# The low parts of Wk's first two pieces made by VectorE in a fused attention kernel, with casts, a store, biases, low parts of h and the last masks in another order

**Profile.** How to read it: one execution, slowest core, us unless ns; L and a number is a source line. 1 busy time by engine, 2 the same in 40 slices (tenths; PEclk the granted TensorE clock), 3 DMA queues, 4 the chain that set the end, 5 groups by cost and what they waited for, 6 DMA issues and landing times.

```text
span 498.5 us, 17211 instructions
## 1 busy us (share of the span) xinstructions
PE 488.1 (98%) x5112; PEld 413.7 (83%) x5112; DVE 430.4 (86%) x2242; ACT 455.2 (91%) x1841; POOL 182.4 (37%) x273
## 2 busy tenths in 40 slices
PE   8999999999999999999999999999999999999996
PEld 7787888888888888888888888888888888888875
DVE  6589998989898898898888889889889888766797
ACT  3789999999999999999989999999999999998996
POOL 5631134334334424433433443433442433321143
PEclk9999999999999999999999999999999999999999
DMA  7656787768878768787776878767786765554432
GB/s 237 201 162 197 226 244 252 217 213 257 265 226 257 246 210 253 237 256 240 236 242 206 272 231 254 248 217 236 239 267 207 243 223 180 152 173 163 151 108 95
DMA packets 114844, 108.90 MB, mean 218 GB/s; under 512 B 12784, under 2 KB 99696, under 8 KB 114800
## 3 DMA queue, kind: packets, MB, share of 16 engines
q1 hardware_dynamic: 114800, 108.45, 69.3%
HBM read 57.28 MB, written 51.12 MB: 217 GB/s over the span
## 4 chain that ended last, share of the span: by engine, by line
PE 92%; DVE 3%; issue 2%; POOL 1%; ACT 1%; DVEq 0%; ACTq 0%; POOLq 0%
PE G_ps L1085 41%; PE S_ps L1157 20%; PE S_ps L1102 10%; PE PT_ps L1140 10%; PE PT_ps L1124 9%; DVE h_lo L847 1%; DVE probsT L935 1%; POOL w_lo L590 1%; DVE probs L901 0%; ACT h_hi L740 0%; PE G_ps L1140 0%; PE G_ps L1172 0%; POOL rstd L582 0%; PE PT_ps L1146 0%; PE S_ps L1166 0%
## 5 line engine op out<-in xcount | busy, mean ns | idle before, releaser
L668 ACT ACTIVATE probs<-probs,negmax 128x128 f32<-128x128 f32 x528 | 204.7, 397 | 0.9 <-DVE negmax L901 0.9
L901 DVE CUSTOM_DVE_ANT_0 probs<-S_ps,bias 128x128 f32<-128x128 f32 x768 | 167.0, 286 | 41.2 <-PE S_ps L1102 40.2
L1085 PE MATMUL G_ps<-h_hi,w_hi 128*128 128x512 f32 x288 | 120.6, 420 | 1.2 <-POOL w_lo L590 0.8
L1085 PE MATMUL G_ps<-h_hi,w_lo 128*128 128x512 f32 x288 | 116.2, 405 | 0.0
L1085 PE MATMUL G_ps<-h_lo,w_hi 128*128 128x512 f32 x288 | 113.1, 394 | 0.0
L689 ACT ACTIVATE probs_blocks<-probs,negmax 128x128 f32<-128x128 f32 x240 | 93.5, 391 | 16.5 <-DVE negmax L901 15.9
L668 ACT ACTIVATION_READ_ACCUMULATOR probs<-probs,negmax 128x1 f32 x528 | 103.5, 196 | 0.0
L575 POOL TENSOR_TENSOR var_eps<-meanvar,eps_col 128x1 f32<-128x1 f32 x64 | 18.9, 295 | 220.0 <-DVE meanvar L824 219.9
L602 POOL TENSOR_TENSOR w_raw<-w_raw,rinv 128x384 f32<-128x384 f32 x60 | 56.4, 939 | 60.1 <-issue 55.8
L623 POOL TENSOR_TENSOR w_raw<-w_raw,x_ring 128x384 f32<-128x384 f32 x63 | 64.6, 1025 | 19.0 <-DVE w_raw L922 10.4
L1085 PEld LDWEIGHTS G_ps<-h_hi,w_hi 128*128 128x128 f32 x288 | 54.1, 188 | 14.9 <-POOL w_lo L590 1.2
(11 more groups left out here) (73 smaller groups left out, 743.4 us busy)
## 6 DMA issues: line engine op xcount, KB each, us to landing
probs_rows<-probs_blocks SPq DMA_DIRECT2D x60, 256.0 KB, 2.2
probs_moved<-probs_rows SPq DMA_DIRECT2D x240, 64.0 KB, 2.5
out_dram<-w_raw SPq DMA_DIRECT2D x63, 192.0 KB, 2.2
x_ring<-in_x_dram SPq DMA_DIRECT2D x62, 192.0 KB, 2.8
w_raw<-out_rows SPq DMA_DIRECT2D x120, 96.0 KB, 2.5
xhat_rows<-xhat_blocks SPq DMA_DIRECT2D x28, 384.0 KB, 3.5
xhat_moved<-xhat_rows SPq DMA_DIRECT2D x112, 96.0 KB, 2.5
out_rows<-xhat SPq DMA_DIRECT2D x15, 384.0 KB, 2.3
```

Source lines behind the costliest of these rows:

```text
L668: last = nc.scalar.activation(p, p, ACT.Exp, bias=negmax[:, e, j * KC + m:j * KC + m + 1], scale=TURN, accum_out=rowsum[:, e, m * HC + j:m ...
L901: return nc.vector.tensor_tensor_reduce(probs[:, a, j, m, :], S_ps[:, j, m * N:(m + 1) * N], bias[(z.par + 1) % 2][:, z.s, :], 1.0, LARGES ...
L1085: mm = nc.tensor.matmul(G_ps[:, u % 2, :], pairs[n][0], pairs[n][1], start=(n == 0), stop=(n == len(pairs) - 1))
```

**Starting point.**

- time, median of 3 runs: 500.38 us (500.05 to 500.71)
- the profiled execution's own time: 500.26 us
- its span: 498.5 us
- TensorE matmuls busy: 488.1 us (98%)
- VectorE busy: 430.4 us (86%)
- ScalarE busy: 455.2 us (91%)
- GpSimd busy: 182.4 us (37%)
- granted TensorE clock in the table of windows, 0 to 485 us: 1.00
- TensorE busy, 50 to 460 us: 409.58 of 410.00 us
- TensorE busy, 485 to 498.5 us: 8.73 of 13.50 us

**Computes.**

```python
h = jnp.maximum(_layernorm(x, axis=-1), 0.0)
q, k, v = (_split_heads(h @ W + b) for W, b in ((Wq, bq), (Wk, bk), (Wv, bv)))
scores = jnp.einsum('bhqd,bhkd->bhqk', q, k) / jnp.sqrt(HD) + beta * adj_e
scores = jnp.where(adj_e > 0, scores, -9000000000000000.0)
probs = softmax(scores)
x = x + jnp.einsum('bhqk,bhkd->bhqd', probs, v).transpose(0, 2, 1, 3).reshape(x.shape)
```

**Modification.** For the first group, the low parts of pieces 3 and 4 are made by VectorE and no longer by GpSimd, which keeps pieces 5 and 7 there; pieces 5 and 6 are cast in the other order. The store of unit 2 goes from slot 2 into slot 1, behind the store of unit 1 and ahead of a normalisation. The biases of sequences 0 to 2 are made in slots 1, 1 and 2 and no longer in 1, 2 and 3. In group 1, the low parts of h for sequences 0 and 1 are made in slot 2 behind the mask, and no longer in slot 1 ahead of that mask. In the last group every sequence now has its four masks of m = 0 first, as before only its first sequence had, and the exponentials wait accordingly.

```diff
-SPLIT_ORDER = [0, 1, 2, 3, 4, 6, 5, 7, 8]
+SPLIT_ORDER = [0, 1, 2, 3, 4, 5, 6, 7, 8]
...
-                        self.masks = ([], [0], [1], [2])[s]
+                        self.masks = ([], [0, 1], [2], [])[s]
...
+                self.first_p = self.static and n == 0
+                self.lows, self.lows_behind = self.parts, []
+                if self.static and n == 1 and s in (1, 2):
+                    self.lows, self.lows_behind = ([], [2])[s - 1], ([], [0, 1])[s - 1]
...
         def fours_first(z):
-            return z.first_a or z.first_f
+            return z.first_a or z.F
...
-                parts = [KC + z.s if z.s < GROUP - 1 else 2 * KC + 1] * (z.static and z.groups(0) == 0)
+                parts = [KC + z.s if z.s < GROUP - 1 else 2 * KC + 1] * (z.static and z.groups(0) == 0 and z.s >= 2)
...
-                if z.static and z.e in (0, B - GROUP) and m == 1:
+                if z.static and (z.e == 0 or z.e >= B - GROUP) and m == 1:
                     act.wait_ge(masked, z.e + 1)
                 if m == 0:
-                    if z.static and z.e == B - GROUP:
-                        act.wait_ge(masked_four, 2)
+                    if z.static and z.e >= B - GROUP:
+                        act.wait_ge(masked_four, z.e - (B - GROUP) + 2)
...
                     for u in STORE_0[z.s]:
-                        store_qk(z, u)
+                        if not z.first_p:
+                            store_qk(z, u)
...
                     for u in STORE_1[z.s]:
                         store_qk(z, u)
+                    if z.first_p and z.s == 1:
+                        store_qk(z, 2)
...
                 if z.A:
                     mask(z)
+                for p in z.lows_behind:
+                    low_part(z, p)
...
                 first = z.static and z.groups(0) == 0
-                if first and z.s == 2:
-                    weights_low(2 * KC)
...
+                if first and z.s == 1:
+                    weights_low(KC + 1)
+                    for p in z.masks:
+                        mask_terms(p)
+                        mask_bias(p)
                 if first:
                     low_part(z, z.s)
+                if first and z.s == 0:
+                    weights_low(KC)
+                if first and z.s == 2:
+                    weights_low(2 * KC)
+                masks = z.masks if not (first and z.s == 1) else []
...
                 if z.T and z.P and not first:
-                    for p in z.parts:
+                    for p in z.lows:
                         low_part(z, p)
...
                     elif z.static and z.groups(0) == 0:
-                        pe.wait_ge(w_lo_pool, u)
+                        if u in (KC, KC + 1):
+                            pe.wait_ge(w_lo_dve, u - 1)
+                        else:
+                            pe.wait_ge(w_lo_pool, min(u, KC))
...
                 if z.static and z.a == 0:
-                    pe.wait_ge(w_lo_dve, KC)
-                    pe.wait_ge(w_lo_pool, 2 * KC)
+                    pe.wait_ge(w_lo_dve, KC + 2)
+                    pe.wait_ge(w_lo_pool, KC + 1)
```

More of the change, by code:

```diff
@@ L1026, in slot @@
                     statistics(q, s)
+                if first and z.s == 1:
[3 more added lines that the diff above has]
+                        mask_bias(p)
                 if first:
                     low_part(z, z.s)
+                if first and z.s == 0:
[3 more added lines that the diff above has]
+                masks = z.masks if not (first and z.s == 1) else []
                 if z.P:
                     if first or not z.stats:
-                        for p in z.masks[:1]:
+                        for p in masks[:1]:
                             mask_terms(p)
@@ L1038, in slot @@
                     transpose_probs(z)
-                for p in z.masks[1:]:
+                for p in masks[1:]:
                     mask_terms(p)
```

**Predicted.** TensorE, 98% busy over the span, was taken to bound the kernel, so gains could come only where it stands still. Gains of 0.25 + 0.79 + 0.6 (about 1.65) gave 500.38 - 1.65 + 0.05 = 498.8 us, range 498.0 to 500.2.

**After the run.** The edit hardly moved the run time (-0.32%).

| | before | after |
|---|---|---|
| time, median of 7 runs each | 500.24 us | 498.67 us (498.50 to 499.29) |
| ratio, 95% interval | | 0.9968 (0.9958 to 0.9978) |
| the profiled execution's own time | 500.26 us | 498.97 us |
| its span | 498.5 us | 497.2 us |

The changed kernel is faster by 0.32%, 1.57 us. The two profiled executions differ by 1.29 us, as the one after was itself 0.30 us over its median, so what follows first accounts for 1.3 us; the other 0.3 comes behind it.

The account below looks back on a forecast made before the run.

Parts of the forecast that it names:

- the four terms of the sum: Gains of 0.25, 0.79 and 0.6 us near the start, and 0 to 0.1 us lost in the last group.
- 0.25 at unit 4: Start: with unit 2's store ahead of normalisation, split and cast, unit 4 starts about 0.25 us sooner.
- 0.79 at unit 5: Start: piece 5's low part is there by about 20.5 us, so unit 5's 0.79 us standstill goes.
- 0.6 in group 1: Sequence 2's values wait 0.75 us for masked_one; low parts of h behind the mask release them, 0.6 kept.
- The last group: Last group: masked_one comes at the sixth mask instead of the third, holding up the values; 0 to 0.1 us lost.
- GpSimd's lighter load: Start: with two pieces fewer and an earlier cast, GpSimd has piece 5's low part by about 20.5 us.
- earlier exponentials: Last group: exponentials begin up to 0.49 us sooner, but TensorE waits for VectorE's copies of probsT, not for them.
- the strongest way to the other side: VectorE falls behind, first masks start no sooner, late masked_one costs the last group 0.3 us three times: 501.3 us; slower 0.05.

**Why the total was forecast right, and which terms were not.**

The forecast was 498.8 us and the kernel took 498.67. The direction, the place of the gain and its main cause were forecast right. None of the four terms of the sum came out at its size, and the errors nearly cancelled, so that the total came out this close is in part luck. The start gained 1.77 us in the traces where 1.65 was forecast: 0.37 for 0.25 at unit 4 (the fifth of the six blocks of matmuls that make q and k), 1.06 for 0.79 at unit 5, and 0.34 for 0.6 in group 1 (the second four sequences). The last group lost 0.5 us where 0.05 was forecast. And the median fell by 0.3 us more than the two profiled executions do, which nothing in the forecast accounts for. It probably lies between 50 and 470 us, where the changed kernel's profiled execution had a stop of 0.3 us, at 105.41 us, that three of its variants with the same code there did not have. Why it comes and goes stays open.

**The main cause is the order of two casts.** In the kernel before, TensorE stood still ahead of unit 5 of the first group, because ScalarE cast piece 6 of the weights ahead of piece 5 and GpSimd could begin piece 5's low part, which unit 5 multiplies with, only at 22.13 us. With that order alone turned round in the kernel before (and VectorE's low part of piece 6 moved behind a low part of h), the time fell by 1.15 us, to 499.10. With it turned back in the changed kernel, the time rose by 1.22 us, to 499.89. So it is enough by itself for three quarters of the gain. Without it almost nothing of the net gain is left, since the 0.69 us still gained at unit 4 and in group 1 and the 0.52 us lost in the last group nearly cancel. Some 0.26 us of the 1.22 is probably another effect: GpSimd's low part, now made beside VectorE's low part of piece 6, took 1.26 us instead of 1.00, and TensorE waited for it.

**Its size was taken too small.** The forecast took the 0.79 us that the matmul's row gave as idle; the measured gain there was 1.06. A matmul's record lasts 0.39 us while the next one starts 0.23 us behind it, so the idle time counted from the end of the record leaves out 0.16 us, and the matmul behind a stop followed after 0.34 us instead of 0.23, another 0.11. 0.79 + 0.16 + 0.11 is 1.06. The idle time of a single row thus understated the stop by 0.27 us. The 0.25 us forecast for unit 4 came to 0.37. The Trainium skill (Perfetto Trace Analysis, "Identifying the Most-Contended Engine") warns that the busy share of the matmuls is a poor measure of headroom because they are pipelined. The trace agrees: the records overlap, 0.39 us each at a distance of 0.23, and in the kernel before matmuls were busy for 98% of the span where weight loads were for 83%.

**GpSimd's lighter load was forecast to be part of that cause; it isn't, but it does something else.** The forecast said that piece 5 would be in time since it was cast sooner and GpSimd had two pieces fewer. With pieces 3 and 4 given back to GpSimd, piece 5 was ready at 21.24 us, still in time. The time rose to 499.24 us all the same. In the trace 0.31 us of that is seen, 0.20 of it at unit 5: GpSimd computed a sequence's shift (the mean's term of its normalisation) later, ScalarE waited 0.63 us for it, and so emptied the bank that unit 5 needs later. VectorE's making of two low parts is thus worth 0.2 to 0.3 us by the traces and up to 0.6 by the medians; the difference between the two stays open.

**The earlier store had a second cause behind it.** The forecast gave unit 4's gain to the store's move ahead of other work. With the store alone put back the kernel took 498.78 us, and TensorE's first 53 us were the same to 0.04 us. The store had been late because a normalisation ahead of it waited for a shift from GpSimd (it started at 17.87 us in the kernel before, after a wait of 0.68 us for that shift, and at 17.00 without a wait with the store put back). Either the move or the relief of GpSimd is enough: with pieces 3 and 4 on GpSimd and the store moved, unit 4 did not wait either, and with both as before it did.

**The low parts of h behind the mask: 0.34 us instead of 0.6.** The mechanism was as forecast, both halves of it: the values of sequence 2 came 0.92 us sooner relative to the scores ahead of them, and the work behind the mask then held up a later step. That step was v, for which the next scores waited, and it took 0.58 us back. With this part alone put back the kernel took 499.07 us, 0.40 more. The forecast named VectorE's lack of slack, but then guessed the share instead of following VectorE's queue to v: 1.02 us of work put ahead of it, on an engine with nothing idle in between.

**The last group: 0.5 us lost instead of 0.05.** This term failed. The forecast saw that the freeing of the bank for the values moves from the third mask to the sixth, which is right, and that earlier exponentials are worth nothing there, which fits: TensorE waited for VectorE's copies as long or longer. But it priced the wait at a tenth at most, in all, though twelve masks follow each other there every 0.21 us, so three masks are 0.63 us. The values of three sequences began 0.14, 0.29 and 0.07 us later relative to the product with v ahead of them. Each delay went on to v, to VectorE's copies and to the next product: from product to product the three slots took 0.16, 0.29 and 0.08 us longer. With the last masks' order alone put back the kernel took 498.17 us, 0.50 less than with the whole change. This part of the change is a loss, hidden under the gain of the start.

The loss that the forecast named as the strongest way to the other side, VectorE falling behind with the first masks, didn't come: the first mask started at 25.94 us against 27.42 before, and VectorE waited 0.90 us for the scores ahead of it.

**What to carry to other kernels.**

Where several engines feed a bottleneck engine in order, first look for the producer whose input comes last: here swapping two casts gave 1.15 us of 1.57, and moving two low parts between engines 0.3 to 0.6. A change that bundles several moves should be priced and tested part by part, since one of these costs 0.5 us and another does nothing beside its neighbours. When an earlier release is bought by putting work behind it, follow the queue of that engine to the next thing that someone waits for; and when an order is changed to serve one waiter early, count the instruction that frees every other waiter.

**What the hardware showed that was not expected.**

VectorE and GpSimd held each other up. In the kernel before, a mask term takes 0.21 us at 32.00 us, where GpSimd is idle. That of sequence 2 took 1.02 us, from 25.52 to 26.54, while GpSimd's low part ran from 25.46 to 26.46:

```profile
25.46 1.00 POOL L590 TENSOR_TENSOR w_lo<-w_raw,w_hi 128x384 fp32r<-128x384 f32 x1
25.52 1.02 DVE L857 TENSOR_SCALAR mask_term<-adj_in 128x128 f32<-128x128 f32 x1
```

That of sequence 1 took 0.66 us, to 23.21, beside a low part that ended at 23.13: both ended 0.08 us behind GpSimd's. In the changed kernel the mask term of sequence 2 ran beside no low part and took 0.21 us. The other way round, in the changed kernel GpSimd's shift took 0.51 us instead of 0.27 while VectorE made a low part of the weights:

```profile
24.49 0.55 DVE L825 TENSOR_TENSOR w_lo<-w_raw,w_hi 128x384 fp32r<-128x384 f32 x1
...
24.67 0.51 POOL L591 TENSOR_SCALAR shift<-meanvar,rstd 128x1 f32<-128x1 f32 x1
```

The Trainium skill (GPSIMD Engine Reference, "Specifications") says that GpSimd shares its SBUF interfaces with VectorE, with contention when a VectorE instruction has two SBUF inputs or runs in a mode that uses both ports. The second pair agrees with its first case, as the low part reads two tensors in SBUF; the first pair fits the second case, but no run here shows in which mode the mask term ran. TensorE waited for none of these. But it did for one in the kernel with only the order of the casts put back: there GpSimd's low part of piece 5 took 1.26 us from 21.54 on, while VectorE made another low part from 21.41 to 21.96, and TensorE's unit 5 waited for it.
